# Second half's router moved ahead of the expert tiles, tiles of both halves in one run, six operand copies on ScalarE's queue

## The edit

In the expert stage the second half's turn, logits and the first two parts of its router stand ahead of the tiles, in a bank of their own; counts, starts and spots follow tile 1 and the owners tile 3. The 46 tiles run in one loop, so the turns of the second half's first tiles are issued while the first half's last tiles are under way, and its loads are issued after the store of tile 18 where it was tile 21. The normalising, the turns and the builds of the second attention's operands are spread over tiles, the fourth build among them; VectorE copies the values ahead of the second half's gates. Of the first group of operand copies, the six of part 1 (first chunk's keys) are begun by ScalarE after its work on the builds; SyncE begins the others. Pair 0 waits for parts 0 and 1 first and for 2 and 3 at its item 4. The first half's logits and counts are placed elsewhere in the last units of the first attention.

```diff
-        self.s_group = [sem(f"s_b_group{n}") for n in range(2)]
+        self.s_group = [sem(f"s_b_group{n}") for n in range(3)]
...
-        engine.wait_ge(self.s_group[n], OPERAND_COPIES * self.FIRST)
+        engine.wait_ge(self.s_group[n], OPERAND_COPIES * (self.FIRST if n == 2 else self.FIRST // 2))
...
         for n in range(len(self.GROUPS)):
             for m in range(self.FIRST):
-                queue.wait_ge(self.s_lo, m + 1)
-                self.copy_group(queue, m, n, self.s_group[n] if n < 2 else self.s_copied[m])
+                if (m, n) != (1, 0):
+                    queue.wait_ge(self.s_lo, m + 1)
+                    self.copy_group(queue, m, n, (self.s_group[m // 2], self.s_group[2], self.s_copied[m])[n])
+    def first_key_copies(self, queue):
+        queue.wait_ge(self.s_lo, 2)
+        self.copy_group(queue, 1, 0, self.s_group[0])
...
-    NEXT_TURN, NEXT_LOGITS, NEXT_COUNTS, NEXT_EXP = 4, 5, 7, 0
+    NEXT_TURN, NEXT_LOGITS, NEXT_COUNTS, NEXT_EXP = 4, {5: 0, 6: 1}, 0, 0
...
                 part_of_values(kt, 0)
+                if u == UNITS - 2 and kt in NEXT_LOGITS:
+                    router.tensor(pe, 0, NEXT_LOGITS[kt], next_logits)
+                if last and kt == NEXT_COUNTS:
+                    router.tensor_counts(pe, 0, next_logits)
...
-    LOAD_AFTER = 21
+    LOAD_AFTER = 18
-    TURN3, COPIED, LOGITS, FIRST, SECOND, COUNTS, STARTS, SPOTS = 1, 2, 3, 4, 5, 6, 7, 8
+    COUNTS, SPOTS, OWNED = 1, 1, 3
-    STATISTICS, RSTD, NORMALISE, TURN, EXP = {10: 0, 15: 1}, 16, 17, 18, 16
-    BUILD = {20: 0, 21: 1, 22: 2}
+    STATISTICS, RSTD, NORMALISE, TURN = {10: 0, 15: 1}, 16, {17: 0, 18: 1}, {18: 0, 19: 1}
+    BUILD = {19: 0, 20: 1, 21: 2, 22: 3}
...
+        router.tensor(pe, 1, 2, route_bank)
+        norm.tensor(pe, 3, spare_banks)
+        router.tensor(pe, 1, 3, route_bank)
+        owners = load_owners(0, 0)
+        for n in range(2):
+            turn(n)
+        for n in range(2 * S):
+            h, s = divmod(n, S)
...
+            gate_up(n, owners[n])
+            if n == COUNTS:
+                router.tensor_counts(pe, 1, route_bank)
+            if n >= 2:
+                down(n - 2, owners[n - 2])
+            if n + 2 < 2 * S:
+                turn(n + 2)
+            if n:
+                turn_hidden(n - 1)
+            if h:
+                if s in TURN:
+                    next_norm.tensor(pe, TURN[s], spare_banks)
+                if s in BUILD:
+                    build(BUILD[s])
...
-        build(3)
         pe.wait_ge(s_y, 2 * S)
         for n in range(4):
             value(n)
...
+        operands.scalar_high(act, 3, BUILD_BANKS[1])
+        operands.scalar_middle(act, 2)
         operands.scalar_middle(act, 3)
+        operands.first_key_copies(act)
...
+        norm.vector_copy(dve, 3, spare_banks)
+        for n in range(2):
+            slot_copy(n)
+        router.vector_first(dve, 1, route_bank)
+        router.vector_second(dve, 1)
+        for n in range(2 * S):
+            h, s = divmod(n, S)
+            product(n)
...
+            if h == 0:
+                if s == SPOTS:
+                    router.vector_starts(dve, 1, route_bank)
+                    router.vector_spots(dve, 1, route_bank)
+                if s == OWNED:
+                    router.vector_owners(dve, 1)
+                    router.vector_shift(dve, 1)
...
+        operands.vector_rest(dve, 3, BUILD_BANKS[1])
         for n in range(4):
             values.vector_copy(dve, n, VALUE_BANKS[n % 2])
+        router.vector_gates(dve, 1)
...
         def pair(g):
-            if g < 2:
-                operands.wait_group(pe, g)
+            if g == 1:
+                operands.wait_group(pe, 2)
...
             for i in range(N):
+                if g == 0 and i in (0, LAST[0]):
+                    operands.wait_group(pe, i // LAST[0])
                 scores(g, i)
```

More of the change, by code:

```diff
@@ L451, in wait_copied @@
         if m < self.FIRST:
-            for n in range(2):
+            for n in range(len(self.s_group)):
                 self.wait_group(engine, n)
     def wait_group(self, engine, n):
-        engine.wait_ge(self.s_group[n], OPERAND_COPIES * self.FIRST)
+        engine.wait_ge(self.s_group[n], OPERAND_COPIES * (self.FIRST if n == 2 else self.FIRST // 2))
     def tensor_project(self, pe, m, bank):
@@ L937, in unit @@
                         next_norm.tensor(pe, c, norm_banks)
[L938 to L942, removed]
                 if last and kt == THIRD_TURN:
@@ L1392, in experts @@
     spare_banks = [pair_banks[n][:, 1, :] for n in range(2)]
+    route_bank = spare_banks[0]
     norm, next_norm = norms[1], norms[2]
@@ L1468, in build @@
         def build(m):
-            pe.wait_ge(next_norm.low, 2)
+            pe.wait_ge(next_norm.low, m // 2 + 1)
             pe.wait_ge(s_wparts, 3)
@@ L1488, in load_owners @@
             return list(values_of)
[L1490 to L1524, removed]
@@ L1525, in tensor @@
-        build(3)
+        router.tensor(pe, 1, 2, route_bank)
[6 more added lines that the diff above has]
+            h, s = divmod(n, S)
+            if s % OWNERS == OWNERS - 2 and len(owners) < S * (h + 1):
+                owners += load_owners(h, len(owners) - S * h)
+            if n == S - 1:
+                owners += load_owners(1, 0)
+            gate_up(n, owners[n])
[12 more added lines that the diff above has]
+                    build(BUILD[s])
@@ L1526, in tensor @@
+        down(2 * S - 2, owners[2 * S - 2])
+        turn_hidden(2 * S - 1)
+        down(2 * S - 1, owners[2 * S - 1])
         pe.wait_ge(s_y, 2 * S)
@@ L1543, in scalar @@
         norm.scalar_rstd(act, 3)
[L1544 to L1565, removed]
+        for n in range(2 * S):
+            h, s = divmod(n, S)
+            silu_of(n)
+            if n:
+                hidden_copy(n - 1)
+            if h:
+                if s == RSTD:
+                    nc.scalar.preload_act_table_set(LN_EXP)
+                    next_norm.scalar_rstd_several(act, 0, 2)
+                    router.scalar_exp(act, 1)
+                if s in TURN:
+                    next_norm.scalar_high(act, TURN[s], spare_banks[TURN[s]], tokens)
+                if s - 1 in BUILD:
+                    operands.scalar_high(act, BUILD[s - 1], BUILD_BANKS[BUILD[s - 1] % 2])
+                if s - 2 in BUILD:
+                    operands.scalar_middle(act, BUILD[s - 2])
+        hidden_copy(2 * S - 1)
+        operands.scalar_high(act, 3, BUILD_BANKS[1])
+        operands.scalar_middle(act, 2)
         operands.scalar_middle(act, 3)
+        operands.first_key_copies(act)
     def vector(dve):
@@ L1590, in vector @@
         norm.normalise(dve, 3)
[L1591 to L1634, removed]
@@ new lines, in vector @@
+        norm.vector_copy(dve, 3, spare_banks)
[3 more added lines that the diff above has]
+        router.vector_second(dve, 1)
+        for n in range(2 * S):
+            h, s = divmod(n, S)
+            product(n)
+            if n >= 2:
+                leave(n - 2)
+            if n + 2 < 2 * S:
+                slot_copy(n + 2)
+            if h == 0:
[5 more added lines that the diff above has]
+                    router.vector_shift(dve, 1)
+            else:
+                if s in ADDS:
+                    dispatch.vector_add(dve, 0, ADDS[s])
+                if s in STATISTICS:
+                    next_norm.statistics(dve, STATISTICS[s])
+                if s in NORMALISE:
+                    dve.wait_ge(dispatch.s_scatter, dispatch.scattered(0))
+                    next_norm.normalise(dve, NORMALISE[s])
+                if s in TURN:
+                    next_norm.vector_low(dve, TURN[s], spare_banks[TURN[s]], tokens)
+                if s - 1 in BUILD:
+                    operands.vector_rest(dve, BUILD[s - 1], BUILD_BANKS[BUILD[s - 1] % 2])
@@ L1635, in vector @@
+        leave(2 * S - 2)
+        leave(2 * S - 1)
+        operands.vector_rest(dve, 3, BUILD_BANKS[1])
         for n in range(4):
             values.vector_copy(dve, n, VALUE_BANKS[n % 2])
+        router.vector_gates(dve, 1)
     return sync, gpsimd, tensor, scalar, vector
@@ L1815, in pair @@
                     operands.wait_copied(pe, m)
-            elif g % GROUP_PAIRS == 0:
+            elif g and g % GROUP_PAIRS == 0:
                 for m in range(g, g + 4):
```

## The program it belongs to

```python
x = x + L0_attn(layernorm(x))             # 16 query heads, one key/value head, softmax
logits = xn @ router_w.T + router_b       # xn = layernorm(x); 8 experts
top_p, top_i = top_k(softmax(logits), 2); top_p /= sum(top_p)
y[e] = (silu(xn @ gate_w[e]) * (xn @ up_w[e])) @ down_w[e]
x = x + sum over e of y[e] * combine[e]
q, k, v = heads of layernorm(x)           # 16 heads of 16, values of 64
A = tril(taylor_exp(q) . taylor_exp(k))   # 1 + s + s*s/2
x = x + rmsnorm(A @ v) @ Wo.T
x = x + (silu(xn @ wg.T) * (xn @ wu.T)) @ wd.T
```

## Where the time went without the edit

| what | value |
|---|---|
| time, median of 3 | 909.84 us (908.24 to 913.17) |
| the profiled execution: time, span | 910.99 us, 909.2 us |
| PE busy, share of the span | 830.1 us, 91% |
| DVE, ACT, POOL busy | 664.0, 581.6, 297.8 us |
| chain of waits: issuing on SyncE's queue at L492 | 10% of the span |
| operand copies of 32 KB, issue to landing, median | 2.0 us |
| a copy issued on ScalarE's queue (L1101), median | 0.68 us |
| VectorE, first small operations of the second half's router (13) | between 411.58 and 415.62 us, 0.21 to 0.23 us each, a tile's work between |
| product of the first expert tile (L1579) | 402.04 us |
| tiles in their steady run, one to the next | 1.63 us |
| PE, 500 to 517 us | busy 4.60 of 17 us, granted clock 0.78 |
| PE, 445 to 455 us | busy 7.12 of 10 us, granted clock 0.66 |

### Its profile

How to read it: one execution, slowest core, us unless ns; L and a number is a source line. 1 busy time by engine, 2 the same in 40 slices (tenths; PEclk the granted TensorE clock), 3 DMA queues, 4 the chain that set the end, 5 groups by cost and what they waited for, 6 DMA issues and landing times.

```text
span 909.2 us, 15880 instructions
## 1 busy us (share of the span) xinstructions
PE 830.1 (91%) x5578; PEld 315.3 (35%) x5578; DVE 664.0 (73%) x1120; ACT 581.6 (64%) x1031; POOL 297.8 (33%) x337
## 2 busy tenths in 40 slices
PE   5799999999999999979898398899889999999897
PEld 2122222232222223136465132233223622322396
DVE  5999999989999995136366479778575379778543
ACT  4079999889999996533345266767565277577522
POOL 2023024403001105503360465545443056344400
PEclk8579999999999997569899799999899998999999
DMA  2301414001123000121421232200220012000001
GB/s 58 41 2 29 84 27 84 6 2 25 20 86 135 2 2 6 56 60 54 123 82 30 74 101 61 69 25 10 66 66 1 1 48 67 26 1 1 0 1 47
DMA packets 46845, 38.15 MB, mean 42 GB/s; under 512 B 8496, under 2 KB 45296, under 8 KB 46704
## 3 DMA queue, kind: packets, MB, share of 16 engines
q1 hardware_dynamic: 44216, 32.48, 13.7%
q0 software_dynamic: 2048, 4.20, 1.6%
q10 hardware_dynamic: 504, 0.46, 0.4%
HBM read 14.50 MB, written 9.18 MB: 26 GB/s over the span
## 4 chain that ended last, share of the span: by engine, by line
PE 30%; SPq 10%; issue 7%; POOL 4%; DVE 2%; ACT 2%; DMA 2%; ACTq 0%; DVEq 0%; POOLq 0%
SPq L492 10%; PE bank L1785 8%; PE pair L1767 5%; PE pair L1448 5%; PE bank L1464 2%; PE pair L2043 2%; PE bank L1806 2%; PE bank L534 1%; PE bank L1798 1%; PE bank L2057 1%; ACT probs L1861 1%; POOL y_parts L1701 1%; PE bank L1456 1%; POOL tokens L390 1%; DMA second_arena<-parts 1%
## 5 line engine op out<-in xcount | busy, mean ns | idle before, releaser
L1139 DVE TENSOR_REDUCE tops<-pair 128x1 f32<-128x1024 f32 x256 | 296.0, 1217 | 18.5 <-PE pair L817 15.6
L1034 ACT ACTIVATE probs<-bank 128x512 f32<-128x512 f32 x512 | 275.9, 596 | 47.4 <-PE bank L840 43.1
L1861 ACT ACTIVATE probs<-pair 128x1024 f32<-128x1024 f32 x192 | 151.8, 807 | 90.3 <-PE pair L1767 89.3
L849 PE MATMUL bank<-probs,v_op 128*32 128x256 f32 x2048 | 174.2, 414 | 4.8 <-ACT work L1047 4.8
L840 PE MATMUL bank<-first_arena,k_op 59*128 59x512 bf16 x480 | 156.5, 402 | 0.0
L817 PE MATMUL pair<-k_op,first_arena 56*128 56x512 bf16 x480 | 149.7, 394 | 4.7 <-DVE tops L1139 2.8
L1934 DVE TENSOR_SCALAR probs<-probs 128x1024 f32<-128x1024 f32 (+3 forms) x160 | 109.3, 691 | 26.9 <-ACT probs L1861 26.3
L1785 PE MATMUL bank<-probs,xnT 128*64 128x512 f32 (+3 forms) x512 | 122.4, 558 | 2.8 <-DVE probs L1934 2.7
L1929 DVE SCALAR_TENSOR_TENSOR probs<-probs,tri 128x256 f32<-128x256 f32 x128 | 79.5, 621 | 54.4 <-ACT probs L1861 53.4
L1697 POOL TENSOR_TENSOR square_sb<-work 128x512 f32<-128x512 f32 x32 | 38.0, 1189 | 153.4 <-ACT work L1870 153.2
L849 PEld LDWEIGHTS bank<-probs,v_op 128*32 128x32 f32 x2048 | 41.5, 111 | 118.5 <-ACT probs L1034 66.8
(11 more groups left out here) (225 smaller groups left out, 1037.6 us busy)
## 6 DMA issues: line engine op xcount, KB each, us to landing
first_arena<-parts SPq DMA_DIRECT2D x85, 64.0 KB, 2.6
second_arena<-parts SPq DMA_DIRECT2D x96, 32.0 KB, 2.0
second_arena<-parts SPq DMA_DIRECT2D x48, 64.0 KB, 2.6
sorted_y<-work SPq DMA_DIRECT2D x46, 64.0 KB
first_arena<-parts SPq DMA_DIRECT2D x72, 32.0 KB, 2.0
x<-x_in SPq DMA_DIRECT2D x4, 256.0 KB, 3.2
gate_up_sb<-gate_w SPq DMA_DIRECT2D x8, 128.0 KB, 4.3
gate_up_sb<-up_w SPq DMA_DIRECT2D x8, 128.0 KB, 4.2
```

The costliest lines, as they stand in the source:

```text
L849: mm = nc.tensor.matmul(banks[2][32 * h:32 * h + 32, cols], v_op[:, tile, :], probs[:, 2 * (kt % 2) + h // 2, h % 2, cols], start=(kt == 0 ...
L1034: nc.scalar.activation(probs[:, 2 * (kt % 2) + h // 2, h % 2, :], bank[:, :], ACT.Exp, scale=SCALE0 / COPIES0).then_inc(s_exp, 1)
L1139: nc.vector.tensor_reduce(tops[:, u, t, h:h + 1], pair_banks[turn % 2][:, :, :], axis=AX.XY, op=ALU.max).then_inc(s_red, 1)
L1861: nc.scalar.activation(probs[:, i % 4, :, q0:CH], pair_banks[i % 2][:, :, q0:CH], ACT.Square, bias=1.0, scale=0.25).then_inc(s_square, 1)
```

## On the chip

The kernel now needs 2.9% less time.

The changed kernel took 882.89 us (median of 4, 882.07 to 886.41) beside 909.8 us before (908.24 to 913.17): a ratio of 0.971, 95% interval 0.967 to 0.975. The forecast was 901.5 us, 895.5 to 906.5. It is 27 us faster where 8.4 us had been forecast. The profiled execution took 882.54 us, its span is 880.8 us, and TensorE's mean granted clock in it is 0.953, before 0.927.

What follows compares the result with a forecast made beforehand. The prediction took TensorE to be bound by what feeds it where the change acts; gains of 6.9 (copies), 0.5 (experts) and 1.0 (fourth build) sum to 8.4 us, giving 901.5 us, range 895.5 to 906.5.

Steps and rivals of the forecast that it cites:

- the sum: Whole kernel: copies 6.9, experts 0.5 and fourth build 1.0 add to 8.4 us gained, giving 901.5 us.
- the expert stage (0.5): Expert tiles: the second half's adds hang on the gathers, which wait for the first half's last store; 0.5 us credited.
- the fourth build (1.0): Fourth build of the second attention's operands, moved inside the expert tiles: about 1 us gained.
- The premise behind the sum: Where the change acts, TensorE is bound by what feeds it.
- some 10 us earlier: Second attention, pair 0: its first four score tiles need 12 copies on two queues, landed near 507.5 us, not 24.
- only 6.9 are kept: Second attention, pair 1: waits for 42 issues on SyncE, starts at 529.4 us instead of 536.3; 6.9 us passes to the end.
- The router ahead of the tiles: Expert tiles: the router's 13 chained operations and the logits stand ahead of the first product; net loss 2 us.
- the seam: Between the expert halves: four tiles took 14.0 us where 6.5 suffice; gives back some 7, less 2 for a load wait.
- The way to slower that was named: Late first product and loads crowding the stores push last store and gathers back 7 us or more; about 910 us.

## Looking back

### Why the prediction was wrong: it left out the clock of the last attention unit

**The cause.** The 27 us are mainly the clock of TensorE in the last unit of the first attention. With the first half's router logits, 16 matmuls of 8 columns, in one block at the end of a tile of the attention, the granted clock fell from 1.00 to 0.50 (from 2.4 to 1.2 GHz) near 352.6 us and stayed there until the attention ended at 393.6 us. With the logits in two blocks of eight, scores and values between, it stayed at 1.00, and the attention ended at 375.9 us. The changed kernel with the logits and the router's counts put back took 903.1 us, 20.2 us more than its 882.9; the kernel before with this part alone took 896.2 us, 14.2 us less than its 910.35. The logits apart and nothing else gave 899.6 us, the counts moved and nothing else 912.3 us (one run each). In all three traces with one block there the clock fell, in all four with two it held. It was not chance of one execution: the mean granted clock was 0.925 to 0.932 in the nine runs of the kernel before, 0.924 to 0.931 in the six with this part put back, 0.946 to 0.950 in the four with this part alone and 0.953 to 0.956 in the four of the changed kernel. What it is about the block that does it is not shown: the same block among the expert tiles left the clock at 1.00.

**The step that failed** is the sum: "6.9 + 0.5 + 1.0 = 8.4 us". It held the second attention's operand copies (6.9), the expert stage (0.5) and the fourth build (1.0), and no term at all for the logits and counts of the first attention, which the diff moves; what stood in that place was worth 14.2 us alone and 20.2 us within the change. The premise behind the sum, that TensorE is bound by what feeds it where the change acts, does not hold there: it was busy 37.00 of 37.00 us at half clock, and no wait is listed. This was in sight before: the trace before shows a granted clock of 0.65 from 345 to 370 us and of 0.56 from 370 to 400 us, with TensorE busy for 25.00 of the first 25.00 us. The question that was not asked was what TensorE had done just before the clock fell, and whether the diff touches it. One line would have raised it, the 16 narrow matmuls in 1.95 us. The trace before alone would not have settled it, since the same line among the expert tiles (1.85 us) has no fall behind it.

**The copies: right.** The first pair of heads of the second attention was to begin "some 10 us earlier", and of these "only 6.9 are kept" at the second pair, which was to wait for its own copies. Measured from the first copy on, pair 0's scores came 10.2 us earlier and pair 1's 6.0; pair 1 waited 1.08 us for its own copies. Behind pair 1 nothing was lost: its lead of 26.8 us was 28.4 at the end. With the first attention's part put back, where the first copy starts at 500.0 us, the two pairs began at 507.2 and 528.7 us; 507.5 and 529.4 had been forecast. With all copies on one queue again the kernel took 888.6 us, 5.7 us more than the change. The Trainium skill, "DMA: Bandwidth & Descriptors", section "Issuing engines are not separate DMA queues", says that starting transfers on several engines saves only the time to initiate them, which is usually small beside the transfer. The trace agrees with the first half, and for a single copy with the second: 0.65 us to start it beside 2.0 us to its landing. In a row of copies it was the other way round: before, 24 of them were started one behind the other from 500.3 to 516.0 us, and the scores that wait for them began at 517.7, so there the initiating was the cost.

**The experts: right piece by piece, too small in the sum.** The router ahead of the tiles was put at a net loss of 2 us, and the seam, the passage from the first half's tiles to the second's, at a gain of 5; in the traces the lead goes from 17.7 us at the attention's end to 16.6 at tile 21, and to 21.2 at tile 26: a loss of 1.1 and a gain of 4.6. For all this up to the first operand copy only 0.5 us were credited, since the gathers were to hold it back, and 1.0 for the fourth build; the lead at the first copy is 20.7 us, 3.0 more than at the attention's end. But this is not a constant. With the attention's end at 375 us and the old order of the tiles, TensorE waited 6.60 us for the sorted tokens; the router ahead runs in that wait. With the attention's end near 393 us the load, begun at 383.9 us, has landed, the router ahead delays tile 0 by 3.8 us, and by the first operand copy the new order of the tiles had brought 0.3 us in all; with the early end it had brought 5.4 (the first copy at 479.6 us, with the first attention's part alone at 484.9). These 5.1 us are most of what is over when the two halves of the change, 14.2 and 7.2 us alone, give 27 together. Up to 1.6 of the 5.1 are the half clock at the seam in the one trace (12.7 us from tile 21 to tile 26, not 11.1), and not the load.

**The rest of the sum, by itself,** came out near the forecast: with the first attention's part undone the kernel took 903.1 us, where 901.5 us had been forecast for what that kernel does (7.2 us gained, where 8.4 had been added up). By the first copy that kernel had gained 0.3 us in its trace and not 1.5; from there to pair 1 it gained 7.2, where 6.9 had been put. The way to slower that was named, loads that crowd the last store and push the gathers back, was not seen: the first gather came 19.0 us earlier, and with the first attention's part undone 1.0 us later, not 7.

### What to carry to other kernels

Before summing what a change does to waits, look for stretches where TensorE's granted clock is 0.5 although it is busy, and at what it did before the clock fell; a diff that touches that line has a term of its own (here 17.7 us of a stretch of 41). A run of very narrow matmuls in one block is worth a look at the clock behind it: in the attention spreading it was worth 10.7 us in its one run, among the expert tiles the same block cost no clock. Work moved ahead of a stage is free only while the stage waits for something else there, so its price changes with every other part that moves the stage's start.

### What the runs showed of the hardware

- The clock fell without any idle time of TensorE in the rows (busy 3.00 of 3.00 us while it fell), behind 16 matmuls of 8 columns in a row, and it did not come back in 37 us in which TensorE was busy throughout. The rows model the ends of matmuls, so they would not show short gaps within the block. In another arrangement a wait of 1.28 us left it at 1.00. The Trainium skill, "TensorE: Matmul & The Clock Gate", section "HAM oscillation — how this bites in real kernels", puts such falls down to gaps in which TensorE is idle, and "What's actually happening" says that activity releases the throttle. The two levels agree with the trace; no gap is listed where the clock fell here, and being busy at half clock did not release it. The same block among the expert tiles (1.85 us, in four traces) left the clock at 1.00. Why it falls behind the block in one place and not in the other, and what would have brought it back earlier, was not tried and stays open.
- A wait of 1.9 us at the seam of the halves was followed by full clock in the changed kernel (gate and up 1.12 us; with all copies on one queue the same, behind 2.05 us) and by half clock with the first attention's part undone (2.04 us), in kernels that are alike there.
